# A ring of four groups of gathered rows in place of six, in a two-layer graph network

**Profiler page.** One profiled execution on the slowest core, in us unless ns is written; L12 is line 12 of the kernel. 1 busy time (PEld: TensorE's weight loads), 2 busy tenths in 40 slices (PEclk: granted clock), 3 DMA queues, 4 the chain that ended last, 5 costly groups with the idle time before them and its releaser, 6 DMA issues.

```text
span 3234.1 us, 74397 instructions
## 1 busy us (share of the span) xinstructions
PE 2458.4 (76%) x20375; PEld 2178.4 (67%) x20376; DVE 1528.1 (47%) x4895; ACT 991.0 (31%) x2344; POOL 2333.1 (72%) x2390
## 2 busy tenths in 40 slices
PE   0778879888888888898856667667767777777787
PEld 0667768777787777787736566657766666676675
DVE  5645545554454555554523344443434444444444
ACT  5212223222233333343332222223223233233333
POOL 4577777777777777777627777777777777777772
PEclk9979888888798898898977777777778787787888
DMA  7233333333333333333343222222222222222221
GB/s 197 70 84 90 89 89 91 90 90 89 87 94 88 93 92 88 90 96 84 83 96 66 53 58 55 58 58 58 61 55 61 59 62 62 61 61 60 63 61 41
DMA packets 350922, 249.44 MB, mean 77 GB/s; under 512 B 226506, under 2 KB 312334, under 8 KB 350628
## 3 DMA queue, kind: packets, MB, share of 16 engines
q0 software_dynamic: 75232, 155.02, 19.0%
q1 hardware_dynamic: 254617, 70.47, 10.4%
q10 hardware_dynamic: 20779, 20.48, 2.1%
HBM read 226.51 MB, written 19.20 MB: 76 GB/s over the span
## 4 chain that ended last, share of the span: by engine, by line
POOL 48%; issue 19%; PE 19%; DVE 4%; DMA 3%; DVEq 2%; ACT 2%; POOLq 1%; SPq 1%; ACTq 1%
POOL rows L670 48%; PE ps_v L766 5%; PE ps_win L806 4%; PE ps_win L790 3%; ACT hr L1374 1%; DVEq L1192 1%; PE ps_b L884 1%; DMA rows<-x_table,idx 1%; PE ps_d L870 1%; PE ps_b L883 1%; PE ps_d L899 1%; DMA hr<-in_x_dram 1%; DMA rows<-h_table,idx 1%; SPq L578 1%; DVEq L1222 1%
## 5 line engine op out<-in xcount | busy, mean ns | idle before, releaser
L670 POOL DMA_INDIRECT rows<-h_table,idx x1156 | 1152.9, 997 | 431.3 <-issue 394.9
L670 POOL DMA_INDIRECT rows<-x_table,idx x1156 | 1152.9, 997 | 410.6 <-issue 402.5
L806 PE MATMUL ps_win<-onehot,rows 128*128 128x80 f32 x4624 | 757.2, 316 | 378.8 <-DMA rows<-x_table,idx 274.6
L806 PEld LDWEIGHTS ps_win<-onehot,rows 128*128 128x128 f32 x4624 | 674.4, 224 | 438.4 <-issue 228.3
L766 PE MATMUL ps_v<-hr,a_blk 125*128 125x128 f32 x4800 | 714.7, 319 | 0.0
L766 PEld LDWEIGHTS ps_v<-hr,a_blk 125*128 125x128 f32 x4800 | 698.2, 235 | 0.0
L1120 DVE SCALAR_TENSOR_TENSOR v_hot<-v_cur,lane 128x42 bf16<-128x42 f32 (+13 forms) x1180 | 435.3, 424 | 197.7 <-PE ps_q L759 190.0
L1396 ACT COPY a_blk<-ps_q 125x224 f32<-125x224 f32 (+5 forms) x504 | 223.5, 480 | 767.5 <-PE ps_q L759 703.0
L790 PE MATMUL ps_win<-onehot,attr 128*64 128x80 f32 x3128 | 316.1, 255 | 122.5 <-DVE onehot L1135 82.5
L790 PEld LDWEIGHTS ps_win<-onehot,attr 128*64 128x64 f32 x3128 | 261.9, 150 | 166.0 <-DVE onehot L1135 87.1
L1135 DVE TENSOR_TENSOR onehot<-lane,rel 128x320 f32<-128x320 f32 x682 | 338.5, 496 | 23.4
(11 more groups left out here) (193 smaller groups left out, 2007.7 us busy)
## 6 DMA issues: line engine op xcount, KB each, us to landing
attr<-in_edge_attr_dram SPq DMA_DIRECT2D x390, 128.0 KB
rows<-h_table,idx POOLq DMA_INDIRECT x1156
rows<-x_table,idx POOLq DMA_INDIRECT x1156
dst_in<-in_dst_dram SPq DMA_DIRECT2D x678, 2.0 KB
idx<-in_src_dram SPq DMA_DIRECT2D x576, 2.0 KB
x_table<-out_sb ACTq DMA_DIRECT2D x50, 125.0 KB
attr<-in_x_dram ACTq DMA_DIRECT2D x50, 125.0 KB
out_dram<-out_sb ACTq DMA_DIRECT2D x50, 125.0 KB
```

What stands on the lines that cost most here:

```text
L670: nc.gpsimd.indirect_dma_start(out=rows[0:parts, s, j, :], out_offset=None, in_=table[:, :], in_offset=bass.IndirectOffsetOnAxis(ap=idx[0: ...
L806: mm = nc.tensor.matmul(ps_win[r % 2][:, 0:WIN], rows[0:parts, rr, j, :], onehot[0:parts, r % 2, j, :], start=(j == 0), stop=(j == TILES - 1))
```

**Starting point.**

- time, median of 3 runs (lowest to highest): 3232.23 us (3228.47 to 3234.52)
- the profiled execution: its own time / its span: 3235.79 us / 3234.1 us
- TensorE busy: 2458.4 us (76%)
- GpSimd busy: 2333.1 us (72%)
- VectorE busy: 1528.1 us (47%)
- ScalarE busy: 991.0 us (31%)
- share of the chain that ended last: GpSimd / issue / TensorE: 48% / 19% / 19%
- gathers of layer 0 and of layer 1: 1156 each, 997 ns mean

**Computes.**

```python
# x: (12500, 128) f32; src, dst: (200000,) int32, sorted by dst; edge_attr: (200000, 64) f32
def _dmpnn_layer(x, src, dst, edge_attr, W_msg, Wih, Whh, bih, bhh):
    msg = jnp.concatenate([x[src], edge_attr], axis=-1) @ W_msg.T
    agg = jax.ops.segment_sum(msg, dst, num_segments=n_nodes)
    return _gru_cell(agg, x, Wih, Whh, bih, bhh)

h = jnp.maximum(_layernorm(x, axis=-1), 0.0)
h1 = _dmpnn_layer(h, src, dst, edge_attr, W_msg1, Wih1, Whh1, bih1, bhh1)
return x + _dmpnn_layer(h1, src, dst, edge_attr, W_msg2, Wih2, Whh2, bih2, bhh2)
```

**Patch.** The buffer `rows`, its semaphores and the counts that go with them have four slots in place of six. The rings of indices and the order of the groups stay; the index slot and the row slot of a group are now numbered apart. A gather now waits for the sum of the group four before it.

```diff
 RING = 6
+RR = 4
...
-        rows = sb("rows", [P, RING, TILES, H])
+        rows = sb("rows", [P, RR, TILES, H])
...
-        rows_loaded = [sem(f"rows_loaded{s}") for s in range(RING)]
+        rows_loaded = [sem(f"rows_loaded{s}") for s in range(RR)]
...
-            return it * SUBS + gi // RING + layer * (STEPS + (gi % RING == 0))
+            return it * (SLOTS // RR) + gi // RR + layer * (ITERS * (SLOTS // RR) + (gi % RR == 0))
...
-                def gather(s, i, parts):
+                def gather(rr, s, i, parts):
                     for j in range(TILES):
                         nc.gpsimd.indirect_dma_start(
-                            out=rows[0:parts, s, j, :], out_offset=None, in_=table[:, :],
+                            out=rows[0:parts, rr, j, :], out_offset=None, in_=table[:, :],
                             in_offset=bass.IndirectOffsetOnAxis(ap=idx[0:parts, i, s, j:j + 1].bitcast(U32), axis=0),
-                        ).then_inc(rows_loaded[s], 16)
+                        ).then_inc(rows_loaded[rr], 16)
 
                 def rows_free(gi):
 
-                    if gi >= RING:
-                        return place_in(layer, gi - RING)
-                    return place_in(layer, gi - RING + SLOTS) - len(order(layer))
+                    if gi >= RR:
+                        return place_in(layer, gi - RR)
+                    return place_in(layer, gi - RR + SLOTS) - len(order(layer))
...
-                        gather(r, i, P)
+                        gather(gi % RR, r, i, P)
...
-                gather(0, 0, REST)
+                gather(0, 0, 0, REST)
...
-                            group(place(layer, it, q), slot(layer, q), gi % RING, P,
+                            group(place(layer, it, q), slot(layer, q), gi % RR, P,
                                   attr_n, gather_use(layer, it, gi))
```

**After the run.** Slower: a run takes 1.4% more time than it did.

The changed kernel takes 3276.67 us (median of 4 runs, 3269.72 to 3281.70), the kernel before in the same comparison 3230.35 us. The ratio is 1.0140, with a 95% interval of 1.0118 to 1.0163: 1.4% slower, 38 to 53 us. The profiled execution took 3275.47 us, its span is 3273.8 us.

A forecast was written before the change was run, and what follows sets the result against it. The prediction took GpSimd's issue of gathers, not TensorE, as the limit. It summed 3232 + 10 (start of layer 0) + 10 (start of layer 1) + 12 (long stretches between) = 3264 us, range 3243 to 3295.

The forecast's parts named there:

- Head start at layer 0: Start of layer 0: with four slots GpSimd starts two groups later, losing 10 us.
- The prediction's rival: After both starts TensorE's backlog sets the pace and absorbs lost run-ahead: about 3234 us; within 0.2% was given 0.06.
- Head start at layer 1: Start of layer 1: GpSimd stops after six groups, not eight, and resumes at the same 1711.4: 10 us, carried to the end.
- The term between the starts: Some TensorE stretches between sums exceed the 20 us ring, above all at layer 0's iteration ends: 12 us, by judgement.
- the prediction's reading: Late in layer 0 TensorE is itself the limit, so nothing is lost there.

**Why the prediction was right, and which step of it failed.**

The kernel gathers rows with GpSimd, one group of four gathers every 5 us, into a ring of slots that TensorE empties; the change cuts the ring from six groups to four. It made the kernel 1.4% slower, 3276.7 us in place of 3230.4. The prediction said slower, 3264 us, within 3243 to 3295. Direction and range held; one of its three terms did not. That the time still lay inside the range is owed to the range, whose upper end was 31 us above the forecast.

**The main cause.** A slot comes free only when TensorE has summed its group, so a ring of four gives GpSimd 20 us of run-ahead and a ring of six 30 us, counted from the end of a group's gathers. Of these 3.4 to 3.7 us go until the group's sum ends, even where TensorE was waiting for the rows. By these numbers about 16.5 us are left from the end of one sum to the end of the next with four slots, and 26.5 with six (an estimate; stretches of 23.5 and 16.5 us stopped GpSimd for 7.7 and 0.9 us in the changed kernel). Wherever TensorE takes longer than the first and not longer than the second, GpSimd stands now and did not before, and since GpSimd sets the pace for most of the time, that is lost. With six slots kept and only the wait moved to the group four before, the kernel lost 55 us (interval of the ratio 1.0149 to 1.0202). So the earlier wait alone is enough for the loss; nothing points to the slots' memory.

**Head start at layer 0: forecast 10 us, measured 8.** The prediction read from the wait's formula that GpSimd would start two groups later. The first gather began at 104.6 us, where before the third group began at 105.4. The third group was 10.5 us late, the first of the next iteration 8.0. With six slots and the nearer wait, on the group four before, in that first iteration alone the kernel took 7.8 us more (ratio 1.0018 to 1.0037). The prediction's rival, that a backlog of TensorE would absorb the lost run-ahead, did not come true.

**Head start at layer 1: forecast 10 us, measured 10 to 11.** GpSimd was to stop after six groups in place of eight; it stopped for 13.3 us where it had stopped for 1.8, and in the first iteration its delay grew by 10.5 us. With the nearer wait in the first iterations of both layers the kernel took 18.6 us more (ratio 1.0037 to 1.0079), 7.8 of them from layer 0.

**The term between the starts: forecast 12 us, measured about 28 (46 less 18.6, uncertain by some 10 by the two intervals), and its reasoning was wrong.** The prediction took the long stretches between two sums to be 19 us, from a place in layer 1, and called that just inside a ring of 20; it put 12 us, by judgement, on those that would pass it at the ends of iterations of layer 0; and it held that late in layer 0 TensorE is itself the limit and loses nothing. The first and the last fail, and with them the 12 us.

- A stretch of 19 us is not inside a ring of four. The 19 us ran from the start of one sum to the end of the next; from end to end they are 17.2 us (2986.57 to 3003.76), and with the 3.7 us of landing and sum that is more than 20. At the same place the changed kernel, with 16.5 us, stopped GpSimd for 0.9 us. In the trace before, ten stretches are longer than 16.5 us, the start of layer 1 left out, and exceed it by about 28 us together. That is an estimate, made after the result; a bound 0.3 us higher or lower moves it by 3 to 4 us.
- The longest stretches were in layer 0, at the end of an iteration, where a group of edge attributes alone, two node chunks and the turn of the loop follow each other. In the trace before, the sums that end at 1225.99 and 1250.20 us are 24.2 us apart, those at the same place one iteration later 24.9. That could have been read ahead; the prediction named the place and guessed the price.
- TensorE was nearly full late in layer 0, but not the limit once the ring was short: between 1200 and 1600 us it waited for rows for 0.3 us before and 19.0 us after. With the nearer wait in the last three iterations of layer 0 alone the kernel took 18.9 us more (ratio 1.0040 to 1.0086), where the prediction's reading gave nothing. TensorE catches up after a long stretch: the ten sums after the one at 1263.82 us ended at 1304.67, 4.1 us each, while GpSimd needs 5 us and more for a group.

**What makes the stretches.** With four slots and all chunks moved behind the last group, not one wait of GpSimd between 230 and 1590 us was longer than the usual 0.3 us, where it had been up to 8.5. The longest stretch between two sums there was 9.2 us, where it had been 24.3. With four slots and the edge-attribute products of the gathered groups left out, the two largest stops stayed (7.8 and 7.7 us for 7.7 and 8.6), and just before them TensorE had waited for rows. So it is the chunks, and for the largest stops one single stretch; a backlog of TensorE from earlier work is seen in one smaller stop, of 4.9 us, of which 1.9 were left without these products.

The Trainium skill, page "Perfetto Trace Analysis", section "Optimization Strategy", says that the same gap repeating on the engine that should be saturated can mean that there is too little SBUF for the next tile, and names the buffer count. The trace agrees: GpSimd, whose gathers are otherwise 0.3 us apart, stands for 1.3 to 8.6 us before the fifth gathered group in six of the twelve iterations of layer 0, and does not with six slots.

Left open: the kernel with six slots and the nearer wait lost 55 us, that with four slots 46 us. The intervals overlap, and the short stops without a releaser (14 us against 5 in the two profiles) would make the difference, but what causes them was not tried. Nor do the parts add up to the whole: the first iterations of both layers (18.6 us) and the last three of layer 0 (18.9 us) leave about 9 us of the 46. The stops in the other iterations may account for them; they had no run of their own.

**What to carry to other kernels.**

A ring must hold the longest stretch that its consumer stays away, not the average. To that stretch, from release to release, add the time from the end of filling a slot to its release, and divide the sum by the producer's time for one slot. Here that is 24.9 and 3.7 us by 5 us, so six slots; no run tried five. Look for the stretch where several irregular pieces of work meet, such as the end of a loop. Here the loads of the two engines are nearly equal, and each stop of one became a stop of the other that neither made up; whether a ring matters less where the loads differ was not tried. A run-ahead that is lost at the start of a stage is lost to the end if its producer then sets the pace.

**What the runs showed of the hardware that was not expected.**

With less work for TensorE its granted clock was lower. Without the edge-attribute products of the gathered groups of layer 0 it issued 2431 matmuls in place of 3013 between 1200 and 1600 us; the mean granted clock there was 0.79 in place of 0.89 (a mean over time at its two levels, 2.4 and 1.2 GHz), and its busy time only fell from 341.06 to 324.71 us. In layer 1, where nothing was left out, the clock was 0.78 without these products and 0.79 with them. The time of the one run, 3278.42 us, lies among those with the products.

GpSimd sometimes stands 0.9 to 1.9 us before the second gather of a group, with no releaser in the profile. With six slots and the nearer wait everywhere it does so in nine of the twelve iterations of layer 0, each time in the fifth group, mostly after a wait for a sum; with the nearer wait in the last three iterations of layer 0, in these three. The same gathers follow each other after 0.3 us in the kernel with four slots at its long stops in layer 0, at 1264.64 and 1397.97 us. The cause is not known.
